# Mixer's first stage: logarithms and final sums of a chunk one period later, three step banks, another order on PE

### What does this kernel compute?

```python
xz = x @ W_in.T
xp, z = jnp.split(xz, 2, axis=-1)
u = xp.transpose(0, 2, 1)
u = lax.conv_general_dilated(u, conv_w, ..., padding=[(k - 1, 0)], feature_group_count=d_inner)
u = jax.nn.silu((u + conv_b[None, :, None]).transpose(0, 2, 1))
x_dbl = u @ W_x.T
dlt, Bm, Cm = jnp.split(x_dbl, [dt_rank, dt_rank + n], axis=-1)
delta = jax.nn.softplus(dlt @ W_dt.T + b_dt)
...
y = y * jax.nn.silu(z)
```

### Which lines change?

On ScalarE a chunk's four logarithms are taken out of its steps and done one period later, after the next chunk's x copies and ahead of its steps; the relu tile has two buffers for that. VectorE's last two sums of a block follow one period later as well, between the next convolution and the next 1 + e; delta's stores follow one chunk later. The step products have three PSUM banks instead of two. PE does the x projections of c + 1, then x_dbl and three steps of c, the first gate of c + 1, the fourth step, and the other three gates. The semaphore of the projections is split in two, and the chunk loops are written out, so all waits are on constants and the priming of semaphores is gone.

```diff
-        relu = m.sb("s1_relu", [P, ND, TC])
+        relu = [m.sb(f"s1_relu{i}", [P, ND, TC]) for i in range(2)]
...
+        RT = 3
...
-        p_dt = [m.ps(f"s1_p_dt{i}", [P, TC]) for i in range(2)]
+        p_dt = [m.ps(f"s1_p_dt{i}", [P, TC]) for i in range(RT)]
...
+                def store_delta(c):
+                    for d in range(ND):
+                        sp.wait_ge(delta_ready, c * ND + d + 1)
+                        sp.dma_start(rows("delta", c, d), delta[:, d, :]).then_inc(delta_out[d], 16)
...
-                with sp.Fori(0, NC) as c:
+                for c in range(NC):
                     for d in range(ND):
-                        sp.wait_ge(z_ready, c * ND + (Z0 + d + 1))
-                        sp.dma_start(D["sz"][d * P:(d + 1) * P, bass.ds(c * TC, TC)], sz[:, d, :]).then_inc(z_out[d], 16)
-                        sp.wait_ge(u_ready, c * ND + (U0 + d + 1))
-                        sp.dma_start(D["u"][d * P:(d + 1) * P, bass.ds(c * TC, TC)], u[:, d, :]).then_inc(u_out[d], 16)
-                    sp.wait_ge(bc_ready, PRIMED + c + 1)
-                    sp.dma_start(D["bc"][:, bass.ds(c * TC, TC)], bc[:]).then_inc(bc_out, 16)
-                    for d in range(ND):
-                        sp.wait_ge(delta_ready, PRIMED + c * ND + (d + 1))
-                        sp.dma_start(D["delta"][d * P:(d + 1) * P, bass.ds(c * TC, TC)],
-                                     delta[:, d, :]).then_inc(delta_out[d], 16)
-
-                sp.wait_ge(bc_out, PRIMED + 16 * NC)
+                        sp.wait_ge(z_ready, c * ND + d + 1)
+                        sp.dma_start(rows("sz", c, d), sz[:, d, :]).then_inc(z_out[d], 16)
+                        sp.wait_ge(u_ready, c * ND + d + 1)
+                        sp.dma_start(rows("u", c, d), u[:, d, :]).then_inc(u_out[d], 16)
+                    sp.wait_ge(bc_ready, c + 1)
+                    sp.dma_start(D["bc"][:, c * TC:(c + 1) * TC], bc[:]).then_inc(bc_out, 16)
+                    if c:
+                        store_delta(c - 1)
+                store_delta(NC - 1)
...
-                def project(c, half):
-
-                    for n in range(ND):
-                        if half == 0:
-                            pe.wait_ge(z_ready, c * ND + (n + 1))
-                        else:
-                            pe.wait_ge(xp_ready, c * ND + (n + 1))
-                        at = (half * ND + n) * P
-                        for k in range(KD):
-                            mm = nc.tensor.matmul(p_proj[n][:], w_in[:, k, at:at + P],
-                                                  xT[:, k, bass.ds(c * TC, TC)], start=k == 0, stop=k == KD - 1)
-                        mm.then_inc(proj_ready, 1)
-
-                def delta_of(c):
-                    pe.wait_ge(dlt_ready, PRIMED + c)
-                    pe.wait_ge(bc_ready, PRIMED + c)
+                def project(c, n, half):
+                    if half == 0 and c:
+                        pe.wait_ge(z_ready, (c - 1) * ND + n + 1)
+                    elif half == 1:
+                        pe.wait_ge(xp_ready, c * ND + n + 1)
+                    at = (half * ND + n) * P
+                    for k in range(KD):
+                        mm = nc.tensor.matmul(p_proj[n][:], w_in[:, k, at:at + P],
+                                              xT[:, k, c * TC:(c + 1) * TC], start=k == 0, stop=k == KD - 1)
+                    mm.then_inc(gate_ready if half else x_ready, 1)
+
+                def x_dbl(c):
+                    if c:
+                        pe.wait_ge(dlt_ready, c)
+                        pe.wait_ge(bc_ready, c)
                     for k in range(ND):
-                        pe.wait_ge(u_ready, c * ND + (U0 + k + 1))
+                        pe.wait_ge(u_ready, c * ND + k + 1)
                         mm = nc.tensor.matmul(p_x[0:RK + 2 * NS, :], w_x[:, k, :], u[:, k, :],
                                               start=k == 0, stop=k == ND - 1)
                     mm.then_inc(xdbl_ready, 1)
-                    pe.wait_ge(dlt_ready, PRIMED + c + 1)
-                    for d in range(ND):
-                        pe.wait_ge(relu_ready, c * ND + (d + 1))
-                        nc.tensor.matmul(p_dt[d % 2][:], w_dt[:, d * P:(d + 1) * P], dlt[:],
-                                         start=True, stop=True).then_inc(dt_ready, 1)
+
+                def step(c, d):
+                    i = c * ND + d
+                    pe.wait_ge(dlt_ready, c + 1)
+                    if i >= RT:
+                        pe.wait_ge(relu_ready, i - RT + 1)
+                    nc.tensor.matmul(p_dt[i % RT][:], w_dt[:, d * P:(d + 1) * P], dlt[:],
+                                     start=True, stop=True).then_inc(dt_ready, 1)
 
                 pe.wait_ge(loaded, 16 * LOADS)
-                project(0, 0)
-                with pe.Fori(0, NC - 1) as c:
-                    project(c, 1)
-                    pe.wait_ge(rest_loaded, 16)
-                    project(c + 1, 0)
-                    delta_of(c)
-                project(NC - 1, 1)
-                delta_of(NC - 1)
+                for n in range(ND):
+                    project(0, n, 0)
+                for n in range(ND):
+                    project(0, n, 1)
+                pe.wait_ge(rest_loaded, 16)
+                for c in range(NC):
+                    more = c + 1 < NC
+                    if more:
+                        for n in range(ND):
+                            project(c + 1, n, 0)
+                    x_dbl(c)
+                    for d in range(RT):
+                        step(c, d)
+                    if more:
+                        project(c + 1, 0, 1)
+                    for d in range(RT, ND):
+                        step(c, d)
+                    if more:
+                        for n in range(1, ND):
+                            project(c + 1, n, 1)
...
                 def silus(c):
...
-                def delta_of(c):
-                    act.wait_ge(xdbl_ready, PRIMED + c + 1)
-                    act.wait_ge(dt_ready, PRIMED + c * ND)
+                def steps(c):
+                    act.wait_ge(xdbl_ready, c + 1)
+                    if c:
+                        act.wait_ge(dt_ready, c * ND)
                     nc.scalar.copy(dlt[:], p_x[2 * NS:2 * NS + RK, :]).then_inc(dlt_ready, 1)
-                    act.wait_ge(bc_out, PRIMED + c * 16)
+                    if c:
+                        act.wait_ge(bc_out, c * 16)
                     nc.scalar.copy(bc[:], p_x[0:2 * NS, :]).then_inc(bc_ready, 1)
-                    act.wait_ge(delta_ready, PRIMED + c * ND)
                     for d in range(ND):
-                        act.wait_ge(dt_ready, PRIMED + c * ND + (d + 1))
-                        nc.scalar.activation(absv[:, d, :], p_dt[d % 2][:], ACT.Abs,
+                        i = c * ND + d
+                        act.wait_ge(dt_ready, i + 1)
+                        if c:
+                            act.wait_ge(ex_ready, i - ND + 1)
+                        nc.scalar.activation(absv[:, d, :], p_dt[i % RT][:], ACT.Abs,
                                              bias=vecs[:, d, KC + 1:KC + 2]).then_inc(abs_ready, 1)
-                        nc.scalar.activation(relu[:, d, :], p_dt[d % 2][:], ACT.Relu,
+                        if c >= 2:
+                            act.wait_ge(delta_ready, i - 2 * ND + 1)
+                        nc.scalar.activation(relu[c % 2][:, d, :], p_dt[i % RT][:], ACT.Relu,
                                              bias=vecs[:, d, KC + 1:KC + 2]).then_inc(relu_ready, 1)
-                        act.wait_ge(abs_ready, c * ND + (d + 1))
+                        act.wait_ge(abs_ready, i + 1)
+                        if c:
+                            act.wait_ge(lost_ready, i - ND + 1)
                         nc.scalar.activation(ex[:, d, :], absv[:, d, :], ACT.Exp, scale=-1.0).then_inc(ex_ready, 1)
+
+                def logs(c):
                     for d in range(ND):
-                        act.wait_ge(ex1_ready, c * ND + (d + 1))
+                        i = c * ND + d
+                        act.wait_ge(ex1_ready, i + 1)
+                        if c:
+                            act.wait_ge(log1p_ready, i - ND + 1)
                         nc.scalar.activation(lnv[:, d, :], ex1[:, d, :], ACT.Ln).then_inc(ln_ready, 1)
 
-                act.sem_inc(z_ready, Z0)
-                act.sem_inc(u_ready, U0)
-                act.sem_inc(relu_ready, RELU0)
                 act.wait_ge(loaded, 16 * LOADS)
                 act.wait_ge(zeroed, 1)
                 take_x(0)
-                with act.Fori(0, NC - 1) as c:
+                for c in range(NC):
                     silus(c)
-                    take_x(c + 1)
-                    delta_of(c)
-                silus(NC - 1)
-                delta_of(NC - 1)
+                    if c + 1 < NC:
+                        take_x(c + 1)
+                    if c:
+                        logs(c - 1)
```

(96 more changed lines are left out.)

### What did one profiled run look like?

How to read it: one execution, slowest core, us unless ns; L and a number is a source line. 1 busy time by engine, 2 the same in 40 slices (tenths; PEclk the granted TensorE clock), 3 DMA queues, 4 the chain that set the end, 5 groups by cost and what they waited for, 6 DMA issues and landing times. The chain is left out here.

```text
span 3596.4 us, 47276 instructions
## 1 busy us (share of the span) xinstructions
PE 3079.4 (86%) x14616; PEld 1363.5 (38%) x14617; DVE 2658.7 (74%) x4941; ACT 2032.8 (57%) x4072; POOL 1011.9 (28%) x860
## 2 busy tenths in 40 slices
PE   8858788788787689999999999999999997629993
PEld 3324344344345454223333333333333323616662
DVE  6758898888895548889888888998876763613335
ACT  6766666666662134566777777677777765202221
POOL 0008877888873124100011000110000103240003
PEclk9868899898898899999999999999999999759997
DMA  4253334333423126100010001100000001541113
GB/s 155 108 157 91 106 102 100 84 97 99 106 71 119 61 89 182 26 7 13 16 39 18 8 7 38 29 13 7 20 3 3 4 2 64 190 160 33 33 32 102
DMA packets 176442, 233.33 MB, mean 65 GB/s; under 512 B 34946, under 2 KB 112004, under 8 KB 175860
## 3 DMA queue, kind: packets, MB, share of 16 engines
q1 hardware_dynamic: 169732, 208.97, 20.4%
q0 software_dynamic: 6512, 21.89, 1.7%
HBM read 156.76 MB, written 73.66 MB: 64 GB/s over the span
## 5 line engine op out<-in xcount | busy, mean ns | idle before, releaser
L1515 ACT ACTIVATE xt<-s_p 128x512 f32<-128x512 f32 (+3 forms) x2304 | 1114.8, 584 | 484.8 <-PE s_p L1411 483.1
L1537 DVE TENSOR_REDUCE s_mx<-s_p 128x1 f32<-128x512 f32 x1792 | 1096.5, 680 | 170.6 <-PE s_p L1400 170.2
L1400 PE MATMUL s_p<-s_ks,s_qs 96*128 96x512 bf16 (+3 forms) x2304 | 822.3, 366 | 36.2 <-DVE s_mx L1537 27.3
L1411 PE MATMUL s_p<-s_qs,s_ks 99*128 99x512 bf16 (+3 forms) x2304 | 821.7, 365 | 20.4 <-ACT xt L1515 11.0
L651 PE MATMUL s_p_y<-s_hC,ident 128*128 128x512 f32 x1024 | 553.7, 660 | 146.5 <-POOL s_hC L489 146.5
L489 POOL TENSOR_TENSOR s_hC<-s_h,s_rep_c 128x2048 f32<-128x2048 f32 x128 | 579.7, 4530 | 178.9 <-DVE s_h L605 131.6
L1366 POOL TENSOR_SCALAR_AFFINE_SELECT xt<-xt 128x128 f32<-128x128 f32 x512 | 149.6, 292 | 1448.5 <-ACT xt L1515 1423.5
L1430 PE MATMUL s_p_oT<-xt,s_v 128*17 128x512 f32 (+3 forms) x4608 | 518.1, 567 | 0.0
L1400 PEld LDWEIGHTS s_p<-s_ks,s_qs 96*128 96x128 bf16 x2304 | 223.2, 97 | 526.1 <-DVE s_mx L1537 298.3
L605 DVE TENSOR_TENSOR_SCAN s_h<-s_dA,s_state,s_p_op 128x512 f32<-128x512 f32 x256 | 325.9, 1278 | 86.9 <-ACT s_state L532 50.4
L1411 PEld LDWEIGHTS s_p<-s_qs,s_ks 99*128 99x128 bf16 x2304 | 222.3, 97 | 344.4 <-ACT xt L1515 233.7
(11 more groups left out here) (225 smaller groups left out, 2914.0 us busy)
## 6 DMA issues: line engine op xcount, KB each, us to landing
s_rep_c<-bc SPq DMA_DIRECT2D x32, 1024.0 KB, 8.6
s_rep_b<-bc SPq DMA_DIRECT2D x16, 1024.0 KB, 8.1
qk<-s_ks SPq DMA_DIRECT2D x66, 128.0 KB
sz<-s_sz SPq DMA_DIRECT2D x32, 256.0 KB, 2.4
u<-s_u SPq DMA_DIRECT2D x32, 256.0 KB, 2.7
delta<-s_delta SPq DMA_DIRECT2D x32, 256.0 KB, 2.0
s_delta<-delta SPq DMA_DIRECT2D x32, 256.0 KB, 3.0
s_u<-u SPq DMA_DIRECT2D x32, 256.0 KB, 3.5
```

The costliest lines, as they stand in the source:

```text
L1400: mm = nc.tensor.matmul(p[:, 0:w], qs[0:SR, q_slot(ph), hh * TC + i * P:hh * TC + (i + 1) * P], ks[0:SR, k_slot(G, kc), hh * TC:hh * TC + ...
L1411: nc.tensor.matmul(p_2[k % R2B][:, off:TC], ks[0:SR + 3, k_slot(G, g), hh * TC + x * P:hh * TC + (x + 1) * P], qs[0:SR + 3, q_slot(ph), hh ...
L1515: nc.scalar.activation(pt[j % RPQ][:, hh, off:TC], p_2[k % R2B][:, off:TC], ACT.Exp, scale=DH ** -0.5).then_inc(exp_ready, 1)
L1537: nc.vector.reduce_max(mx[:, ph % 2, hh * 4 + i, kc:kc + 1], p_1[n % R1B][:, 0:w], AXX).then_inc(s1_taken, 1)
```

### What were the times without the change?

| | |
|---|---|
| median of 3 runs | 3594.25 us (3591.28 to 3597.65) |
| the profiled execution: time, span | 3598.09 us, 3596.4 us |
| mean granted TensorE clock over the span | 0.923 |
| PE, VectorE, ScalarE busy over the whole span | 86%, 74%, 57% |
| first instructions of the scan stage | 240.24 us |
| period of a chunk in the first stage | 27.3 us |
| stretch 88 to 116 us: PE, VectorE, ScalarE busy | 24.79, 21.15, 21.38 of 28 us |
| the same stretch: granted clock, DMA share | 0.88, 0.30 |

### What was expected?

ScalarE was taken to bound the period at 23.0 us. Six periods saving 4.3 us each (25.6 us), plus 3.5 us in the first, less about 2.1 us in the last, gave 27 us: 3567 us, between 3556 and 3581.

### What happened to the run time?

New time over old: 0.9977, so close to no change.

The kernel became faster, by less than half of what was forecast: 3585.82 us median of nine runs (3583.14 to 3590.20) against 3595.93 us of nine runs of the kernel before. The ratio is 0.9977, with a 95% interval of 0.9968 to 0.9985, that is 8 us (5 to 12); the two medians are 10.1 us apart.

The account below looks back on a forecast made before the run.

Parts of the forecast that it names:

- The wait for x_dbl should vanish: ScalarE, each period: the previous chunk's logarithms, 1.28 + 2.19 us, fill its 3.05 us wait between x copies and dlt copy.
- The new period is 23.0 us, bound by ScalarE, with PE's gates under it: Chunk loop: 27.28 - 3.05 - 1.25 = 23.0 us a period, set by ScalarE, with VectorE's sums and PE's gates under it.
- PE's 24.1 us of occupied time: PE, each period before the change: occupied about 24.1 us at clock 0.88, some 21 us at full clock.
- 0.7 of the 2.0 us of waits for x projections stay: ScalarE, each period: x projections start earlier, so 0.7 of 2.0 us of waits stays and 1.25 us goes.
- Three table loads a period stay: Each period keeps three table loads; if the logarithms' table held the exponential, one 1.28 us load would go, some 9 us better.
- The first period: First chunk period: it loses its logarithms, saving 3.5 us.
- The last: Last chunk period: an extra set of logarithms against a shorter wait, losing about 2.1 us.
- The way to the other side that was named: PE stays at half clock after the dlt wait, doubling steps and gates: period about 29.5 us, kernel 3608 us; slower 0.04.
- PE no longer puts all gates behind the steps: PE, each period: next x projections start once the first silu frees its bank, ending about when ScalarE reaches the last copy.

### Why was the prediction right or wrong?

The main cause of the measured outcome: moving the logarithms, and the last sums behind them, one period later fills ScalarE's wait of 3 us a period for x_dbl, and all of the gain hangs on that (with this delay alone undone, the kernel took 3596.50 us against 3595.21 us of the kernel before); but PE then became the bound, at a mean granted clock of 0.85 and not at full clock, so the period fell from 27.30 to 25.92 us and not to 23.0 us. Spare 128-row matmuls in PE's remaining wait, for dlt, raised the clock to 0.97 and brought the kernel to 0.9950 of before, from 0.9977; spare 16-row matmuls of the same length left the clock at 0.85 and the kernel at 0.9981.

- "The wait for x_dbl should vanish": right. It took 18.3 us in six periods before and doesn't occur after.
- "The new period is 23.0 us, bound by ScalarE, with PE's gates under it": this is the step that failed. The period was 25.92 us, bound by PE. The forecast took PE's 24.1 us of occupied time at a clock of 0.88 and turned it into 21 us at full clock, without a reason for the clock to rise; it went down, to 0.85. And it left PE's wait for dlt, 1.2 us in each period, out of that time. As an estimate, the forecast's own 21 us at 0.85 is 24.7 us, and with the wait 25.9 us, close to the period that was measured. Even at full clock PE's leg had hardly any room: one loop of 24.49 us, in which only one gate ran slow (3.68 in place of 1.98 us), would have been 22.8 us, the wait included. Six periods at 2.9 us each are 17.5 us, nearly all of the 18.8 us by which the medians miss the forecast of 3567 us.
- "0.7 of the 2.0 us of waits for x projections stay": wrong by the same cause. The waits became 15.1 us in six periods, 2.5 us a period, since PE arrived late.
- "Three table loads a period stay": right. The load for the exponential still stands behind the logarithms.
- The first period saved 2.5 us, and its start came 1.4 us earlier, 3.9 us together against 3.5 forecast. The last lost 2.95 us against 2.1: PE waited 3 us for dlt there, and the four steps then ran nearly all at half speed (7.00 us, against 3.69 us for four at full speed).
- The way to the other side that was named, steps and gates at half speed behind the wait, was the mechanism that did occur. It was taken to be all or nothing, with a small chance and a period of 29.5 us; it came in part of each period, of 24.4 to 28.2 us. It should have been a term of the sum.
- ScalarE's bound itself was nearly right in size: with spare 128-row matmuls in the wait for dlt, the periods behind a first gate at full speed took 23.47 us, 0.5 us over the forecast. With the first gate moved ahead of all four steps the kernel took 3574.51 us, a ratio of 0.9936, which is 23 us of the 27 us that were forecast.
- The forecast also said that PE no longer puts all gates behind the steps. In the loop that was a small move, of one gate ahead of the fourth step; and at half speed it costs: with the four steps in one run again and the logarithms still delayed, the kernel took 3579.66 us, a ratio of 0.9958, and the period was 24.55 us. So about 1.4 of the 2.9 us by which the period missed go with this move; the other 1.5 us are there without it, with PE still the bound at a clock of 0.88. What share of the 1.4 us is ScalarE's wait for the fourth step and what share the better clock stays open.

### What carries over to other kernels?

When a change takes the wait out of one leg of a loop, the other leg is to be costed at the clock that the trace shows for it, not at full clock: an occupied time at a mean clock of 0.88 may only be scaled up if something in the change raises the clock. Where a trace shows PE's clock falling behind a stretch of narrow products, try wide work that has to be done anyway between them, as the first gate here: moved ahead of all four steps, it raised the clock from 0.85 to 0.93 and was worth 15 us more than the change. That move also takes the fourth step out from behind the gate, which by itself was worth about 7 us (3579.66 us); the intervals of the two ratios, 0.9920 to 0.9953 and 0.9944 to 0.9972, overlap a little, so this run alone doesn't settle how much of the 15 us is the clock's.

### What did the runs show of the hardware?

PE's clock was not kept up here by PE never waiting. With the wait for dlt filled by 16-row products PE was busy in 140.00 of 140 us, and the granted clock was 0.85, as with the wait; filled by 128-row products of the same length it was 0.97. What about the products makes this difference was not taken further apart. The two levels are seen in one operation: the four matmuls of a gate took 1.98 us or 3.78 us.

The Trainium skill, page "TensorE: Matmul & The Clock Gate", section "What's actually happening", says that the gate passes 1.2 or 2.4 GHz by how busy PE has been recently. The two levels agree with the 1.98 and 3.78 us here; but being occupied was not enough here, for with the 16-row filling PE was occupied all the time and ran at 0.85. The measurement decides.

The loss also varies from period to period: equal work took between 24.44 and 28.18 us in one execution. What sets which period is hit was not tried.
